# A vision-transformer tower on one core: where the first stage turns its tokens, normalises its probabilities, ranks its rows and saves its pair weights

## The chip, the cores and the metric

The kernel runs on one core of a Trainium2 chip. A core has five engines with queues of their own: TensorE (PE in the profile; its weight loads are shown as PEld), VectorE (DVE), ScalarE (ACT), GpSimd (POOL) and SyncE (SP), which here only issues transfers. They wait for one another through semaphores. The metric is the device time of the kernel in microseconds (us), as a median of several runs. A profile shows one execution.

## The reference

The input is 128 images of 3 x 224 x 224. Each image becomes 196 patch tokens of 64 values and a class token, 197 tokens. Then follow attention and a mixture of experts:

```
h = concat(cls_tok, patches(x) @ W.T + b)          # 128 x 197 x 64
h = h + attn(layernorm(h), Wq, Wk)                 # one head; the values are the normed tokens
n = layernorm(h); xn = layernorm(n) * gamma + beta
logits = xn @ Wr + br                              # 8 experts
top_vals, top_idx = top_k(logits, 2); w = softmax(top_vals)
y = sum over the 2 experts of w * (gelu(xn @ W1[e] + b1[e]) @ W2[e] + b2[e])   # exact gelu
h = h + y
```

Everything is in float32.

## The kernel before

**Tiling.** Four images form a quad. Two images lie on the two halves of the 128 partitions (64 values each), two beside each other along the columns: a tile of 128 x 394. There are 32 quads. For the first 24 (`SPARSE`) the tokens are sorted by their pair of experts and computed in blocks of 128 rows that share a pair; for the last 8 (`DENSE`) all eight experts are computed for every token.

**First stage.** A loop over steps t from -2 to 33, written out for each engine (`step`). Three quads are in work in step t: quad t+2 is embedded from pixels (`embedding`, in four parts of 24 chunks in all, L455), quad t+1 gets its first layer norm and its products z (L593, `qk_block`), and quad t goes through attention: scores (L468), maxima on DVE (L1141), exponentials on ACT (`exps`, L740), reciprocals of the row sums on DVE (`reciprocals`, L1146), normalisation of the probabilities (`normalize`: on ACT at L749 for q = 1 and 2, on DVE at L1151 for q = 0 and 3), their transposes on PE (`transpose_probs`, L480), copies out of the bank (`take_probsT`, L756 and L1158) and the product with the tokens (`weigh`, L493). The variance of the first norm is formed on PE (L582, L583), its logarithm and exponential on ACT (L789, L796), and the normed tile xn on DVE (L1193); z follows on PE. Quad t-1 is finished: if it is one of the 24, PE turns its tokens into rows (`turn_rows`, L504) in the bank that also holds the variance (`var_bank`), ACT copies them out (L779) between the two exponentials of q = 1, and PE forms the raw logits (`raw_logits`, L527 and L529) in the bank of the centred tile, after ACT has copied that tile out (xc1, L793). If it is one of the last 8, PE forms its second variance (L510) and normed logits (L537).

**Ranking.** Four quads are a batch; six batches of the 24 quads are ranked. `ROUTE_START` is the step in which batch 0 begins, 6 in this kernel; each batch takes four steps (phases 0 to 3), and DVE does its 31 small operations (`place`) in four slots of each step (`route`). Phase 0 needs the row scales from ACT (`row_scales`, two small activations, at the end of the step before). In phase 2 slot 0 holds the comparison with all pairs (L992) and slot 1 the pair count (L996), and PE forms the ranks at the end of the step (`rank_rows`, L546 and L549). Phase 3 forms the target rows (L1019, L1023). In the step after the last batch, `count_blocks` makes the table of blocks in 12 operations. POOL scatters the rows of a quad with eight indirect transfers (L1375), beginning `BATCH` = 4 steps behind `ROUTE_START`. The dense tokens are ranked by `choice` in steps 29 to 33.

**SP's queue.** SP issues in the written order. It loads quad u (2.35 MB, L314) when the embedding of quad u-2 is done. From u = 2 on, each load is followed by one lot of pair weights (`save_pairs`, five transfers, L340, the first lots the largest; eight lots), and the first lot stands behind a wait for the setup of the experts, a save of padding rows (L347) and a wait for the pair biases from POOL. After the last load SP waits for the table of blocks (L357), then writes 28 lots of padding whose places it reads from the table (L359, L360), then the table, and then the dense tokens' weights, which DVE has turned (`turn_weights`, L930): `save_weights` (L372), `spread_weights` (L379). Then come the waits for all scatters and the loads of the second stage's blocks.

**Second stage.** 176 sorted blocks and 64 turns of a dense expert are interleaved; SP loads each block's rows and pair weights (L385 to L388), POOL scatters the results (L1400).

Of the kernel before, what the change touches and what calls it, by code (L numbers as in the profile page):

```python
# [5 lines left out]
def vit_block_program(nc, x, tok_w, columns, wq, wk, w1, b1, wr, br, w2, b2, mats, priority, tables, ranks, pads,  # L6
# [9 lines left out]
    ACT = mybir.ActivationFunctionType  # L16
    AX = mybir.AxisListType

    P = 128
# [4 lines left out]
    T = 2 * N  # L24
    D = P // 2
    E = w1.shape[1]
# [28 lines left out]
    HALF_NB = NB // 2  # L55
    PAIR_COLS = pair_weights.shape[2]
    SLOTS = 24
    ROUND = 2.0 ** 23

    ctx = ExitStack()  # L60
    with ctx:
# [6 lines left out]
        def wait(engine, semaphore, count):  # L68
            if count > 0:
                engine.wait_ge(semaphore, count)  # L70
# [42 lines left out]
        def h1_of(u):  # L113
            return h1_store[:, u % BATCH if u < SPARSE else BATCH + u - SPARSE, :]
# [112 lines left out]

        ROUTE_START = BATCH + 2  # L230
        DENSE_START = SPARSE + BATCH + 1

        def sorting(t):
# [11 lines left out]
        def last_quad(count):  # L245
            return min(count, NQ)
# [61 lines left out]
        with nc.Block() as block:  # L308

            @block.sync  # L310
            def _(sp):
# [17 lines left out]
                def save_pairs(i, first_row, others):  # L329


                    count = others.stop - others.start
                    to = pair_weights[first_row:first_row + count, :, :].rearrange("c p h -> p c h")
                    lo = w1_gamma[0:D, i, :].unsqueeze(1).to_broadcast([D, count, P])
                    w2_lo = w2_sb[:, i, :].unsqueeze(1).to_broadcast([P, count, D])
                    pair = FIRST_PAIR[i] + others.start - i - 1
                    for dst, src in ((to[0:D, :, 0:P], lo), (to[D:P, :, 0:P], w1_gamma[D:P, others, :]),
                                     (to[:, :, P:P + D], w2_lo), (to[:, :, P + D:2 * P], w2_sb[:, others, :]),
                                     (to[:, :, 2 * P:PAIR_COLS], pair_bias[:, pair:pair + count, :])):
                        sp.dma_start(dst, src).then_inc(pairs_saved, 16)  # L340

                for u in range(2, NQ):
                    load(u, u % 2)
                    i = u - 2
                    if i == 0:
                        sp.wait_ge(setup_vec, SETUP_ALL)
                        sp.dma_start(sorted_rows[PAIRS * CAP:PAIRS * CAP + PAIRS * P, :], pads[PAIRS * P:2 * PAIRS * P, :])\  # L347
                            .then_inc(pads_saved, 16)
                        sp.wait_ge(pair_bias_ready, 4 * (E - 1))
                    if i < E - 1:  # L350
                        save_pairs(i, FIRST_PAIR[i], slice(i + 1, E))
                    elif i == E - 1:

                        save_pairs(E - 2, PAIRS, slice(E - 1, E))


                sp.wait_ge(table_vec, TABLE_VEC)  # L357
# [64 lines left out]
            def _(pe):  # L422
# [14 lines left out]
                def step(t, p, has):  # L437
# [47 lines left out]
                    def weigh(k):  # L485
                        for half in range(2):
                            pe.wait_ge(pT_ready[half], 2 * t + k + 1)
                        if k == 0:
                            pe.wait_ge(xnT_ready, t + 1)
                            wait(pe, h1_ready, t)  # L490
                        for jc in range(2):
                            for half in range(2):
                                last = nc.tensor.matmul(pv_bank[D * half:D * half + D, k * N:k * N + N],  # L493
                                                        xnT[p][0:ROWS[jc], k, jc, D * half:D * half + D],
                                                        probsT[half][0:ROWS[jc], jc, :],
                                                        start=(jc == 0), stop=(jc == 1))
                        last.then_inc(pv_done, 1)

                    def turn_rows():
                        pe.wait_ge(h1_ready, t)  # L500
                        wait(pe, xnT_ready, last_quad(t + 1))
                        for n in range(CHUNKS):
                            s = (n // 2) * N + START[n % 2]
                            last = nc.tensor.transpose(var_bank[0:C, n * P:n * P + P], h1_of(t - 1)[:, s:s + C], identity)  # L504
                        last.then_inc(hT_done, 1)

                    def second_variance():
# [4 lines left out]
                            .then_inc(var2_done, 1)  # L512

                    def variance_taken():
                        if not ln2:
                            return
                        if rows_of:
                            pe.wait_ge(hT_taken, t)
                        else:
                            pe.wait_ge(log2_ready, t - SPARSE)  # L520

                    def raw_logits():
# [187 lines left out]
            def _(act):  # L710
# [4 lines left out]
                def exponent():  # L715
                    nc.scalar.activation(exp_gap[:, :], gap[:, :], ACT.Exp, scale=-1.0).then_inc(exp_gap_ready, 1)
# [11 lines left out]
                def step(t, p, has):  # L728
# [5 lines left out]
                    def exps(q, chunks=(0, 1)):  # L734
                        half = q % 2
                        if chunks[0] == 0:
                            act.wait_ge(nmax_ready, 4 * t + q + 1)
                            wait(act, pT_done, 4 * t + q - 1)
                        for c in chunks:
                            last = nc.scalar.activation(probs[half][:, c, :], s_bank[half][0:C, c * N:c * N + N],  # L740
                                                        ACT.Exp, bias=nmax[:, q, c:c + 1],
                                                        accum_out=psums[:, q, c:c + 1])
                        if c == 1:
                            last.then_inc(exp_done, 1)

                    def normalize(q):
                        act.wait_ge(rsum_ready, 4 * t + q + 1)
                        for c in range(2):
                            last = nc.scalar.activation(probs[q % 2][:, c, :], probs[q % 2][:, c, :], ACT.Copy,  # L749
                                                        scale=rsums[:, q, c:c + 1])  # L750
                        last.then_inc(probs_ready[q % 2], 1)
# [10 lines left out]
                    if dense_phase == 3:  # L762
                        act.wait_ge(dense_vec, DENSE_VEC * dense_batch + 12)
                        exponent()
                    if att:
                        exps(0)
                    if ln1:
# [5 lines left out]
                        exps(1)  # L773
                    if att and ln1:
                        exps(1, (0,))
                    if ln2:
                        if t - 1 < SPARSE:
                            act.wait_ge(hT_done, t)
                            nc.scalar.copy(rows_all[:, t - 1, :, 0:D], var_bank[0:C, :].rearrange("p (m d) -> p m d", d=D))\  # L779
                                .then_inc(hT_taken, 1)  # L780
                        else:
                            act.wait_ge(var2_done, t - SPARSE)
                            nc.scalar.activation(stat2[:, :], var_bank[:, 0:T], ACT.Ln, bias=eps2[:, :], scale=1.0 + EPS)\
                                .then_inc(log2_ready, 1)
                    if att and ln1:
                        exps(1, (1,))
                    if ln1:
                        act.wait_ge(var1_done, t + 2)
                        nc.scalar.activation(stat1[:, :], var_bank[:, 0:T], ACT.Ln, bias=eps1[:, :])\  # L789
                            .then_inc(log1_ready, 1)  # L790
                    if ln1:
                        wait(act, xc2_ready, t)
                        nc.scalar.copy(xc1[o][:, :], xc_bank[:, 0:T]).then_inc(xc1_ready, 1)  # L793
                    if ln1:
                        act.wait_ge(log1_ready, t + 2)
                        nc.scalar.activation(stat1[:, :], stat1[:, :], ACT.Exp, scale=-0.5)\  # L796
                            .then_inc(rstd1_ready, 1)
                    if att:
                        normalize(1)
                    if ln2 and t - 1 >= SPARSE:  # L800
                        act.wait_ge(log2_ready, t - SPARSE)
                        nc.scalar.activation(stat2[:, :], stat2[:, :], ACT.Exp, scale=-0.5)\
                            .then_inc(rstd2_ready, 1)
                    if att:
                        take_probsT(0)
                    if att:
                        exps(2)
                        exps(3)
                        normalize(2)
                    if dense_phase is None:  # L810
                        act.wait_ge(dense_vec, DENSE_VEC * dense_batch + 12)
                        exponent()
                    if att:
                        take_probsT(2)
                    if t % BATCH == 1 and 0 <= t // BATCH - 1 < SORTED_BATCHES:
                        row_scales(t // BATCH - 1)
                    if emb:
                        act.wait_ge(tok_done, t + 3)
                        wait(act, h_kept, t + 1)
# [689 lines left out]
```

## Time and profile before

| | |
|---|---|
| median of 3 runs | 968.42 us (967.5 to 969.31) |
| the profiled execution | 968.87 us, span of the core 967.0 us |
| PE busy | 728.8 us, 75% of the span |
| DVE busy | 628.2 us, 65% |
| ACT busy | 537.8 us, 56% |
| POOL busy | 424.0 us, 44% |
| mean granted TensorE clock | 0.903 of full speed |

Busy shares are averages over stages with different limits. The first stage lasts until about 514 us by its last z product and the second begins with SP's block loads at 571 us. PE's matmuls are pipelined, so consecutive rows overlap. A row of a timeline is one instruction or several of one line merged; the bracket at its end tells how long the engine was idle before it and which instruction ended the wait.

### The profile page before, as it was taken

The page shows a single profiled execution, that of the slowest core. Times are in us where ns is not written, and L with a number is a line of the kernel's source. Part 1 is how long each engine was busy: PE and PEld are TensorE (multiplying, and loading weights), DVE is VectorE, ACT ScalarE, POOL GpSimd, SP SyncE. Part 2 cuts the span into 40 slices and gives each one's busy share as a digit, 9 for nine tenths or more (in the row PEclk, how much of TensorE's full clock was granted, in tenths as well). Part 3 has the DMA queues.
Part 4 walks back from the last instruction along what each step waited for, and adds up shares of the span by engine and source line. Part 5 has one row for each costly group of instructions (what it writes and reads, how often), then busy time and mean ns, then how long its engine had stood idle before and what let it go on. Part 6 is the DMA issues. An engine that isn't in the chain of part 4 may idle for free.

```text
span 967.0 us, 19001 instructions
## 1 busy us (share of the span) xinstructions
PE 728.8 (75%) x5538; PEld 442.7 (46%) x5538; DVE 628.2 (65%) x1980; ACT 537.8 (56%) x1654; POOL 424.0 (44%) x474
## 2 busy tenths in 40 slices
PE   5878998989899898989877107766868676666772
PEld 2445554655555554545545004434545344344441
DVE  1535667777777777778786305775857666575773
ACT  1446656565666657566665105664747565655562
POOL 0200000175665756667657600453535444453545
PEclk8889999999999999999996558997979797989896
DMA  9898544445354554535301283346465555646430
GB/s 362 164 228 221 211 143 164 171 146 212 117 215 138 192 177 152 199 132 211 120 11 39 42 166 91 103 105 160 113 155 123 144 134 135 145 126 157 109 96 28
DMA packets 97769, 141.50 MB, mean 146 GB/s; under 512 B 51571, under 2 KB 87539, under 8 KB 93683
## 3 DMA queue, kind: packets, MB, share of 16 engines
q1 hardware_dynamic: 85891, 129.29, 46.5%
q0 software_dynamic: 11776, 11.00, 3.9%
q8 instruction: 46, 0.75, 0.3%
q14 instruction: 56, 0.46, 0.2%
HBM read 123.60 MB, written 18.55 MB: 147 GB/s over the span
## 4 chain that ended last, share of the span: by engine, by line
PE 40%; SPq 36%; issue 10%; ACT 6%; DVE 4%; DMA 3%; POOL 1%; POOLq 0%; ACTq 0%; DVEq 0%
PE psum L455 13%; SPq L385 13%; SPq L388 9%; SPq L386 8%; PE psum L480 6%; PE psum L493 5%; PE psum L593 3%; ACT probs L749 2%; DMA xt<-x_in 2%; PE psum L468 2%; ACT stat L789 2%; SPq L360 2%; PE psum L527 2%; PE psum L529 2%; PE psum L504 2%
## 5 line engine op out<-in xcount | busy, mean ns | idle before, releaser
L1400 POOL DMA_INDIRECT out_sorted<-sorted_result,block_rows x176 | 172.6, 981 | 235.1 <-DVE sorted_result L1280 211.7
L1375 POOL DMA_INDIRECT sorted_rows<-rows_all,row_at x192 | 199.1, 1037 | 62.0 <-issue 60.4
L455 PE MATMUL psum<-xt,tok_w_sb 128*64 128x392 f32 x768 | 157.7, 522 | 13.6 <-DMA xt<-x_in 13.6
L656 PE MATMUL psum<-mats_sb,normed 128*128 128x128 f32 x176 | 36.1, 315 | 146.3 <-DVE normed L1297 146.2
L1387 POOL TENSOR_TENSOR h_store<-hidden_hi,hidden_lo 128x394 f32<-128x394 f32 x32 | 32.8, 1025 | 225.8 <-DVE hidden_lo L1239 172.1
L851 ACT ACTIVATE pair_gelu<-psum,block_pair 128x128 f32<-128x128 f32 x352 | 97.7, 374 | 48.8 <-PE psum L668 48.4
L740 ACT ACTIVATE probs<-psum,nmax 99x197 f32<-99x197 f32 x256 | 109.0, 433 | 26.3 <-DVE nmax L1141 25.6
L1287 DVE BATCH_NORM_STATS2 stats<-block_rows 128x6 f32<-128x64 f32 x176 | 38.7, 220 | 110.7 <-DMA block_pair<-pair_weights 110.7
L656 PEld LDWEIGHTS psum<-mats_sb,normed 128*128 128x128 f32 x176 | 20.2, 154 | 188.0 <-issue 188.0
L843 ACT COPY normed_T<-psum 128x256 f32<-128x256 f32 (+1 forms) x64 | 30.0, 469 | 129.8 <-PE psum L656 129.5
L480 PE MATMUL psum<-mats_sb,probs 99*99 99x99 f32 x512 | 69.6, 271 | 41.3 <-ACT probs L749 41.2
L480 PEld LDWEIGHTS psum<-mats_sb,probs 99*99 99x99 f32 x512 | 53.5, 171 | 90.5 <-ACT probs L749 52.8
L1141 DVE TENSOR_REDUCE nmax<-psum 99x2 f32<-99x394 f32 x128 | 69.0, 559 | 29.1 <-PE psum L468 28.7
L455 PEld LDWEIGHTS psum<-xt,tok_w_sb 128*64 128x64 f32 x768 | 48.9, 140 | 61.0 <-issue 45.7
L1158 DVE COPY probsT<-psum 99x394 f32<-99x394 f32 x64 | 36.4, 568 | 59.8 <-PE psum L480 59.8
L1297 DVE TENSOR_SCALAR normed<-block_rows,mean_var 128x128 f32<-128x128 f32 x176 | 65.1, 370 | 6.6 <-DVE mean_var L1291 0.2
L668 PE MATMUL psum<-normed_T,block_pair 64*128 64x128 f32 x352 | 65.8, 326 | 0.0
L666 PE MATMUL psum<-normed_T,block_pair 64*128 64x128 f32 x352 | 65.8, 326 | 0.0
L836 ACT ACTIVATE gelu<-psum,b_full 128x788 f32<-128x788 f32 x64 | 60.6, 947 | 1.4 <-PE psum L639 1.4
L639 PE MATMUL psum<-xn_store,w_gamma 64*128 64x394 f32 x256 | 61.3, 560 | 0.0
L468 PE MATMUL psum<-xn,z 64*99 64x197 f32 x512 | 59.9, 354 | 0.0
L493 PE MATMUL psum<-probsT,xnT 98*64 98x197 f32 (+1 forms) x512 | 59.0, 352 | 1.0 <-issue 0.7
(181 smaller groups left out, 1630.8 us busy)
## 6 DMA issues: line engine op xcount, KB each, us to landing
xt<-x_in SPq DMA_DIRECT2D x31, 2352.0 KB
block_pair<-pair_weights SPq DMA_DIRECT2D x176, 129.5 KB, 2.1
wb<-w_rows SPq DMA_DIRECT2D x16, 788.0 KB, 10.0
block_rows<-sorted_rows SPq DMA_DIRECT2D x176, 34.0 KB, 1.7
sorted_rows<-rows_all,row_at POOLq DMA_INDIRECT x192
out_sorted<-sorted_result,block_rows POOLq DMA_INDIRECT x176, 2.5
xt<-x_in SPq DMA_DIRECT2D x3, 784.0 KB, 5.9
out_dense<-result SPq DMA_DIRECT2D x8, 197.0 KB, 10.2
```

The costliest lines, as they stand in the source:

```text
L385: at = sp.value_load(block_table[0:1, b:b + 1], min_val=0, max_val=PAIRS * CAP_BLOCKS + PAIRS - 1)
L386: sp.dma_start(block_rows[s][:, :], sorted_rows[bass.ds(at * P, P), :]).then_inc(block_loaded[s], 16)
L388: sp.dma_start(block_pair[s][:, :], weights).then_inc(block_loaded[s], 16)
L455: last = nc.tensor.matmul(tok_bank[D * half:D * half + D, 0:2 * PATCHES], tok_w_sb[:, c, :], xt[p][:, c, half, :], start=(c == 0), stop=(c ...
L468: last = nc.tensor.matmul(s_bank[half][0:C, c * N:c * N + N], z[p][a:b, s:s + C], xn[p][a:b, k * N:k * N + N], start=True, stop=True)
L480: last = nc.tensor.transpose(pT_bank[half][0:C, o0:o0 + C], probs[half][:, ic, START[jc]:START[jc] + C], identity[0:C, 0:C])
L493: last = nc.tensor.matmul(pv_bank[D * half:D * half + D, k * N:k * N + N], xnT[p][0:ROWS[jc], k, jc, D * half:D * half + D], probsT[half][ ...
L740: last = nc.scalar.activation(probs[half][:, c, :], s_bank[half][0:C, c * N:c * N + N], ACT.Exp, bias=nmax[:, q, c:c + 1], accum_out=psums ...
L851: last = nc.scalar.activation(pair_gelu[k % 2][:, n, h, :], bank[:, n, :], ACT.Gelu, bias=bias[:, 2 * P + h:2 * P + h + 1])
L1141: nc.vector.tensor_reduce(nmax[:, q, :], s_bank[half][0:C, 0:T].rearrange("p (c n) -> p c n", c=2), axis=AX.X, op=ALU.max, negate=True).th ...
L1375: nc.gpsimd.indirect_dma_start(sorted_rows, bass.IndirectOffsetOnAxis(row_at[:, u // BATCH, r:r + 1], 0), rows_all[:, u, m, :], None).then ...
L1400: nc.gpsimd.indirect_dma_start(out_sorted, bass.IndirectOffsetOnAxis(block_rows[s][:, ID:ID + 1].bitcast(u32), 0), sorted_result[s][:, :], ...
```

## The change

1. `turn_rows` writes the turned tokens into the bank of the attention product (`pv_bank`) in place of `var_bank`. PE's wait for the copy out of it moves from the variance to the first `weigh` of the step.
2. On ACT the copy of the turned tokens (`rows_all`) leaves its place between the two exponentials of q = 1 and follows `take_probsT(0)`. `normalize(1)` goes ahead of the logarithm of the variance. The copy xc1 leaves its place between logarithm and exponential and follows `normalize(2)`, with a wait for xn.
3. `ROUTE_START` is 5 in place of 6; `row_scales` goes to the beginning of a batch's phase 0. With it the table of blocks and the scatters come one step earlier.
4. On SP the pair weights are saved from u = 6 on, behind every second load, and the padding rows with the last lot.

```diff
+    SAVE_START = 6
...
-        ROUTE_START = BATCH + 2
+        ROUTE_START = BATCH + 1
...
                 for u in range(2, NQ):
                     load(u, u % 2)
-                    i = u - 2
+                    i, odd = divmod(u - SAVE_START, 2)
+                    if odd:
+                        continue
                     if i == 0:
                         sp.wait_ge(setup_vec, SETUP_ALL)
+                        sp.wait_ge(pair_bias_ready, 4 * (E - 1))
+                    if 0 <= i < E - 1:
+                        save_pairs(i, FIRST_PAIR[i], slice(i + 1, E))
+                    elif i == E - 1:
+
+                        save_pairs(E - 2, PAIRS, slice(E - 1, E))
                         sp.dma_start(sorted_rows[PAIRS * CAP:PAIRS * CAP + PAIRS * P, :], pads[PAIRS * P:2 * PAIRS * P, :])\
                             .then_inc(pads_saved, 16)
-                        sp.wait_ge(pair_bias_ready, 4 * (E - 1))
...
                             wait(pe, h1_ready, t)
+                            wait(pe, hT_taken, min(t, SPARSE))
...
-                        wait(pe, xnT_ready, last_quad(t + 1))
                         for n in range(CHUNKS):
                             s = (n // 2) * N + START[n % 2]
-                            last = nc.tensor.transpose(var_bank[0:C, n * P:n * P + P], h1_of(t - 1)[:, s:s + C], identity)
+                            last = nc.tensor.transpose(pv_bank[0:C, n * P:n * P + P], h1_of(t - 1)[:, s:s + C], identity)
...
+                    if phase == 0:
+                        row_scales(batch)
...
                     if att and ln1:
                         exps(1, (1,))
+                    if att:
+                        normalize(1)
                     if ln1:
                         act.wait_ge(var1_done, t + 2)
                         nc.scalar.activation(stat1[:, :], var_bank[:, 0:T], ACT.Ln, bias=eps1[:, :])\
                             .then_inc(log1_ready, 1)
-                    if ln1:
-                        wait(act, xc2_ready, t)
-                        nc.scalar.copy(xc1[o][:, :], xc_bank[:, 0:T]).then_inc(xc1_ready, 1)
-                    if ln1:
...
-                    if att:
-                        normalize(1)
...
                     if att:
                         take_probsT(0)
+                    if ln2 and t - 1 < SPARSE:
+                        act.wait_ge(hT_done, t)
+                        nc.scalar.copy(rows_all[:, t - 1, :, 0:D], pv_bank[0:C, :].rearrange("p (m d) -> p m d", d=D))\
+                            .then_inc(hT_taken, 1)
                     if att:
                         exps(2)
                         exps(3)
                         normalize(2)
+                    if ln1:
+                        act.wait_ge(xn_ready, t + 2)
+                        wait(act, xc2_ready, t)
+                        nc.scalar.copy(xc1[o][:, :], xc_bank[:, 0:T]).then_inc(xc1_ready, 1)
```

## Rows read from the trace of the kernel before

**Rows 1.** Page, chain of work that ended last, by engine

```profile
PE 40%; SPq 36%; issue 10%; ACT 6%; DVE 4%; DMA 3%; POOL 1%; POOLq 0%; ACTq 0%; DVEq 0%
```

**Rows 2.** Stretches: length, each engine's busy us, clock, DMA share, GB/s

```profile
54.00:424.00 370.00, 337.88 (x2490) 204.34 (x2488) 261.73 (x669) 226.17 (x726) 152.72 (x167) 1.00 0.53 175
```

**Rows 3.** Waits: who waited for whom, total us, times, longest us

```profile
PE psum L480 <- ACT probs L749: 41.2, 32, 1.3
...
PE psum L455 <- DMA xt<-x_in: 13.6, 2, 6.9
```

**Rows 4.** Timeline of step 10, phase 0: start us, us, instruction; ACT, DVE, PE

```profile
194.90 0.61 ACT L779 COPY rows_all<-psum 99x512 f32<-99x512 f32 x1
...
196.56 0.59 ACT L789 ACTIVATE stat<-psum,eps 128x394 f32<-128x394 f32 x1 [0.64 <-PE psum L583]
...
197.42 0.54 ACT L796 ACTIVATE stat<-stat 128x394 f32<-128x394 f32 x1
197.85 0.80 ACT L749 ACTIVATE probs<-probs,rsums 99x197 f32<-99x197 f32 x2
198.55 0.48 ACT L756 COPY probsT<-psum 99x394 f32<-99x394 f32 x1
...
196.01 0.16 DVE L1146 RECIPROCAL rsums<-psums 99x2 f32<-99x2 f32 x1
...
197.99 0.57 DVE L1193 TENSOR_TENSOR xn<-psum,stat 128x394 f32<-128x394 f32 x1
...
196.46 0.91 PE L468 MATMUL psum<-xn,z 64*99 64x197 f32 x8
198.71 0.59 PE L480 MATMUL psum<-mats_sb,probs 99*99 99x99 f32 x4 [1.34 <-ACT probs L749]
...
200.03 0.93 PE L593 MATMUL psum<-xn,qk_block 128*128 128x394 f32 x2
```

**Rows 5.** Timeline of step 12, phase 2: second reciprocals and z

```profile
227.59 0.15 DVE L1146 RECIPROCAL rsums<-psums 99x2 f32<-99x2 f32 x1
...
230.46 0.93 PE L593 MATMUL psum<-xn,qk_block 128*128 128x394 f32 x2
```

**Rows 6.** Timeline of step 13, phase 3: second reciprocals and z

```profile
243.37 0.15 DVE L1146 RECIPROCAL rsums<-psums 99x2 f32<-99x2 f32 x1
...
246.70 0.93 PE L593 MATMUL psum<-xn,qk_block 128*128 128x394 f32 x2
```

**Rows 7.** Timeline of step 28, phase 2 beside dense tokens

```profile
475.97 0.15 DVE L1146 RECIPROCAL rsums<-psums 99x2 f32<-99x2 f32 x1
...
479.08 0.93 PE L593 MATMUL psum<-xn,qk_block 128*128 128x394 f32 x2
```

**Rows 8.** Timeline of the start: SP's load, PE's embeddings and z

```profile
24.31 6.49 PE L455 MATMUL psum<-xt,tok_w_sb 128*64 128x392 f32 x24
...
37.71 1.00 SPq L314 DMA_DIRECT2D xt<-x_in  x1
...
39.40 0.93 PE L593 MATMUL psum<-xn,qk_block 128*128 128x394 f32 x2
...
53.11 2.88 PE L455 MATMUL psum<-xt,tok_w_sb 128*64 128x392 f32 x8 [6.72 <-DMA xt<-x_in]
...
62.02 0.93 PE L593 MATMUL psum<-xn,qk_block 128*128 128x394 f32 x2
...
77.24 0.93 PE L593 MATMUL psum<-xn,qk_block 128*128 128x394 f32 x2
```

**Rows 9.** Timeline of the turn to the second stage: DVE and SP

```profile
514.39 0.32 DVE L1071 CAST pad_at<-pair_next 1x28 int32<-1x28 f32 x1
...
515.72 35.84 SPq L360 DMA_DIRECT2D sorted_rows<-pads_in  x28
...
544.69 0.44 DVE L930 STREAM_TRANSPOSE w_turned<-w_tok 128x256 f32<-128x256 f32 x1
...
552.29 3.64 SPq L372 DMA_DIRECT2D w_rows<-w_turned  x8
```

More of the change, by code:

```diff
@@ L343, in _ @@
                     load(u, u % 2)
-                    i = u - 2
+                    i, odd = divmod(u - SAVE_START, 2)
+                    if odd:
+                        continue
                     if i == 0:
                         sp.wait_ge(setup_vec, SETUP_ALL)
-                        sp.dma_start(sorted_rows[PAIRS * CAP:PAIRS * CAP + PAIRS * P, :], pads[PAIRS * P:2 * PAIRS * P, :])\
-                            .then_inc(pads_saved, 16)
                         sp.wait_ge(pair_bias_ready, 4 * (E - 1))
-                    if i < E - 1:
+                    if 0 <= i < E - 1:
                         save_pairs(i, FIRST_PAIR[i], slice(i + 1, E))
@@ L354, in _ @@
                         save_pairs(E - 2, PAIRS, slice(E - 1, E))
+                        sp.dma_start(sorted_rows[PAIRS * CAP:PAIRS * CAP + PAIRS * P, :], pads[PAIRS * P:2 * PAIRS * P, :])\
+                            .then_inc(pads_saved, 16)
                 sp.wait_ge(table_vec, TABLE_VEC)
@@ L514, in variance_taken @@
                     def variance_taken():
[L515 to L519, printed above, removed]
+                        if ln2 and not rows_of:
                             pe.wait_ge(log2_ready, t - SPARSE)
@@ L775, in step @@
                         exps(1, (0,))
[L776 to L784, printed above, removed]
+                    if ln2 and t - 1 >= SPARSE:
+                        act.wait_ge(var2_done, t - SPARSE)
+                        nc.scalar.activation(stat2[:, :], var_bank[:, 0:T], ACT.Ln, bias=eps2[:, :], scale=1.0 + EPS)\
+                            .then_inc(log2_ready, 1)
                     if att and ln1:
                         exps(1, (1,))
+                    if att:
+                        normalize(1)
                     if ln1:
@@ L814, in step @@
                         take_probsT(2)
-                    if t % BATCH == 1 and 0 <= t // BATCH - 1 < SORTED_BATCHES:
-                        row_scales(t // BATCH - 1)
                     if emb:
```

## The prediction

> **What bounds the kernel now.** The chain of waits on the page comes first: followed back from the last instruction, 40% of the span is PE and 36% SP's issue queue [rows 1]. The stretches say where: from 54 to 424 us PE is busy for 337.9 of 370 us at a granted clock of 1.00 [rows 2]. So in the first stage what PE doesn't wait for costs nothing, and each of its gaps costs its full length. The second stage is issued by SP in a fixed order and begins when SP comes to it; the change edits nothing in it, so an earlier start moves it as a whole.
>
> The list of waits names two large gaps of PE [rows 3]: the probability transposes at L480 wait 41.2 us for the normalisation at L749, 32 times, and the embedding at L455 waits 13.6 us for pixels, twice, of which the longer at the very start is no part of the change. One routed step (t=10) shows how the first arises [rows 4]. PE starts its second scores at 196.46 and is done with them 0.91 us later; the transposes of the second head begin at 198.71, after 1.34 us of nothing. Meanwhile ACT takes the logarithm (196.56), a copy, the exponential (197.42) and only then the normalisation (197.85). Its input, the reciprocal row sums, was begun at 196.01. The normalisation is late by its place in ACT's order, not by its data.
>
> **A formula for one step.** I count from the start of the product L593 (z) as it is now, 200.03. Let r be the start of the second reciprocals; here r = 196.01 - 200.03 = -4.02. With normalisation first, ACT begins it at r + 0.19 (0.16 reciprocal, 0.03 to arrive). It holds ACT for 0.70 (197.85 to 198.55) and is finished after 0.80, so the transposes can start at r + 1.03, but not before the scores end at 196.46 + 0.91, that is -2.66. The logarithm starts at r + 0.89, but not before its variance is there (196.56, -3.47). From its start: 0.62 to the exponential (0.59 and 0.03), 0.57 to the product xn (0.54 and 0.03), 0.57 and 0.03 more to z, 1.79 in all. From the transposes to z PE has 1.32 us of its own work (198.71 to 200.03). The new z is the later of log + 1.79 and transposes + 1.32 [rows 4].
>
> - Phases 0 and 1 of a batch: log at -3.13, z at -1.34; transposes at -2.66, z at -1.34. Gain 1.34, the whole gap. I read phase 1 as phase 0, both having two short ranking operations in that slot.
> - Steps without ranking (now t=0 to 5, then t=0 to 4): the reciprocals start as early or earlier, gain 1.34.
> - Phase 2, whose slot holds the long pair count: r = 227.59 - 230.46 = -2.87. Log at -1.98, z at -0.19. Gain 0.19: the wait for DVE takes the place of the wait for ACT [rows 5].
> - Phase 3: r = 243.37 - 246.70 = -3.33. Log at -2.44, z at -0.65. Gain 0.65 [rows 6].
> - Phase 2 beside a dense token step (t=28): r = 475.97 - 479.08 = -3.11. Gain 0.43 [rows 7].
>
> **What the moved pieces cost.** The copy of the turned tokens leaves its place between the two exponentials of head 1, where it took up to 0.61 us of ACT (194.90); that only makes the second reciprocals' input earlier. It now follows the first copy of transposed probabilities, and weigh(0) waits for it. In phase 0 it ends at about log -3.13 + 0.62 + 0.43 (197.42 to 197.85) + 0.4 + 0.61 = -1.1, and weigh(0), which comes behind z, 0.93 wide on PE, wants it at -1.34 + 0.93 = -0.4: nothing. In phase 2 it ends at +0.1 against 0.7: nothing. If that cover went, each further microsecond would be paid once in each of 24 steps. The two heads' exponentials behind it start up to 1.0 later in phase 2 than now, yet PE still has z, weigh(0) and the last part of the embedding, some 3 us, before it asks for the third head. The copy xc1 (0.4 on ACT), behind the third normalisation, is asked for by the logits only after two more transposes and the turn of xn: nothing; bounded from 0 to 0.5 us a step. The turn itself into the other bank waits only for what DVE finished before: nothing. The row scales, now ahead of the first exponentials in phase 0, are two activations of 32 columns where the logarithm of rows 4 has 394 and takes 0.59 us, beside a wait for DVE's maxima: between 0 and 1.2 in six steps, nearer to 0 by their width; I take 0.
>
> **The start.** Now z to z is 62.02 - 39.40 = 22.62 us over t=0 to 1 and 77.24 - 62.02 = 15.22 a step later: 7.40 too much. PE waits 6.72 us at 53.11 for the pixels of quad 3, and the first embedding part after it takes 2.88 us for eight products. SP issued that load only at 37.71, behind the padding rows, a wait for the pair biases and the first five pair saves [rows 8]. With the saves from the seventh quad on, the load goes when quad 1's embedding is done (24.31 + 6.49 = 30.80), with no save in front or beside it. It has 15 us to land; the other loads of this size meet a step of 15.2 without a stall. Gain 7.40, bounds 0 and 7.40; I take 7.4.
>
> **The turn to the second stage.** The table of blocks is finished at 514.39 + 0.32 in step 30; SP then writes 28 padding lots one by one from 515.72 for 35.84 us, and only at 552.29 saves the dense tokens' weights, which DVE had turned at 544.69 + 0.44 = 545.13 [rows 9]. SP is late by 7.16. With ranking from the fifth step the table is made in step 29. One step is about 15 us [rows 8], so the padding ends some 7 us ahead of the turned weights (15.2 less 7.16, less the 1.2 that the last two steps gain) instead of 7.16 behind. Gain 7.1, what is late next being DVE's last dense choice. POOL's scatters move a step ahead with it, and DVE's work of one step is only spread over other steps: the table's two long operations come into step 29 and leave step 30.
>
> **The sum.** Start 7.4; five steps without ranking 5 x 1.34 = 6.7; five batches of 1.34 + 1.34 + 0.19 + 0.65 = 3.52, 17.6; the last batch beside dense tokens 1.34 + 1.34 + 0.43 + 0.65 = 3.8; step 29, now with the table, 0.2; step 30, freed of it, 1.0 (estimate between 0 and 2). First stage 36.7. With the turn, 43.8. The profiled execution took 968.87 us (span 967.0): 925.1. The median of the runs, 968.42, lies 0.45 lower: **924.6 us**. With each cost at its worse end inside this mechanism (xc1 0.2 a step over 30 steps, row scales 0.1 over six, nothing at step 30) it is 932; with phases 2 and 3 better than read, 918.
>
> **Rivals.**
> - *DVE is late in every routed step.* If phases 0, 1 and 3 behaved like phase 2, 26 steps would bring 0.19: 7.4 + 6.7 + 4.9 + 1.0 + 7.1 = 27.1, 941.3. For it: xn and PE meet within 0.01 us in phase 0 by my formula. Against: row 196.01 is 0.5 ahead of the logarithm. Chance 0.12.
> - *The start of the second stage doesn't move by itself* (SP or POOL late in another place): 36.7 alone, 931.7. Against: SP has nothing else to issue between the last pixels and the table. Chance 0.10.
> - *The saves starve later pixels.* The first two lots, the largest, now go behind the loads of quads 6 and 8 and in front of those of quads 7 and 9; two stalls like today's cost 14.8, 939.4. Against: in the old order the later lots, one a step, left the step at 15.22 as soon as quad 3 was over [rows 8], and now every second step is free. Chance 0.08. The Trainium skill, DMA: Bandwidth & Descriptors (Queues, rings and completion order), says that an engine consumes one ring's descriptors in ring order; by it a load does wait behind a save issued before it. The row at 53.11 agrees so far that the load issued at 37.71 behind the first lot was not there for 15.4 us.
> - *The stall at the start stays* (the load is late by bandwidth): 932.0. Chance 0.03.
> - *Slower: the turned tokens' copy holds PE.* weigh(0) now waits for an ACT copy behind the logarithm, exponential and a probability copy. It decides from a slip of 0.6 us on (phase 2's margin) and makes the kernel slower when it slips by 0.6 + 43.8/24 = 2.4 us a step. At 3 us: 24 x 2.4 = 57.6, 982. Against: no ACT operation of the step is longer than 0.80. Chance 0.04.
>
> **How the numbers follow.** The forecast has 0.63, with its own range 918 to 932. The range for 8 in 10 runs from 914, below which the rows give no reserve, to 940, leaving out the first rival and the slower one. A measurement of this kernel tells 0.2%, some 2 us, from no change. Every case but the last is faster: faster 0.94, same 0.02, slower 0.04.
>
> **What would show it.** L480 waits for L749 under 10 us in place of 41.2, nearly all in phases 2 and 3, and L593 for xn in the same steps; plain steps are 13.9 long. L455 waits for pixels once. The first weights are saved at once behind the turn on DVE, with SP waiting. Wrong would be: waits of L493 for the copy of turned tokens, waits of L527 for xc1, a second pixel stall, or a first stage that is not about 37 us shorter.

## The result and the profile after

The changed kernel took 927.91 us (925.16 to 929.96 in 4 runs) where the kernel before took 968.31: a ratio of 0.958, 95% interval 0.955 to 0.961. In a later session the ratio was 0.959 (0.956 to 0.962). The profiled execution took 925.16 us, its span is 923.4; predicted for it was 925.1. It is the shortest of the four: the median lies 3.3 above the forecast of 924.6. The ratios leave out the single execution in a slow state (1637.59 us at a clock of 0.467, of the kernel with the later saves).

In the changed kernel's chain of waits PE's share fell from 40% to 35% and DVE's rose from 4% [rows 1] to:

```profile
PE 35%; SPq 34%; DVE 14%; issue 10%; ACT 5%; DMA 1%; POOL 0%; POOLq 0%; DVEq 0%; ACTq 0%
```

The list of waits (who waited for whom: total us, times, longest us) tells the same by name. It answers [rows 3], where PE lost 41.2 us at the transposes and waited twice for pixels:

```profile
ACT probs L748 <- DVE rsums L1144: 27.0, 30, 1.9
...
PE psum L483 <- ACT probs L748: 9.2, 14, 1.1
...
PE psum L458 <- DMA xt<-x_in: 6.9, 1, 6.9
...
PE psum L592 <- DVE xn L1191: 6.0, 15, 1.8
```

PE's wait for the normalisation (now L748) is down to 9.2 us, 14 times: in phases 2 and 3 of the first five batches, in phase 2 of the sixth, in step 29 with the table (1.1, the longest), and in the last two attention steps. In its place ACT waits 27.0 us for DVE's reciprocals. The list has no wait of PE for the turned tokens' copy or for xc1, and only the first wait for pixels is left.

The next two fences are timelines of the changed kernel (start us, us, engine, line, instruction; the bracket is the idle time before it and its releaser). First step 9, phase 0 of a batch; it answers [rows 4]:

```profile
164.35 0.81 ACT L748 ACTIVATE probs<-probs,rsums 99x197 f32<-99x197 f32 x2 [0.76 <-DVE rsums L1144]
165.06 0.57 ACT L787 ACTIVATE stat<-psum,eps 128x394 f32<-128x394 f32 x1
165.66 0.53 ACT L790 ACTIVATE stat<-stat 128x394 f32<-128x394 f32 x1
...
166.47 0.59 ACT L800 COPY rows_all<-psum 99x512 f32<-99x512 f32 x1
...
164.61 0.91 PE L471 MATMUL psum<-xn,z 64*99 64x197 f32 x8
165.45 0.59 PE L483 MATMUL psum<-mats_sb,probs 99*99 99x99 f32 x4
165.97 0.88 PE L458 MATMUL psum<-xt,tok_w_sb 128*64 128x392 f32 x4
166.85 0.93 PE L592 MATMUL psum<-xn,qk_block 128*128 128x394 f32 x2
```

The normalisation stands ahead of the logarithm, and none of PE's four rows has a bracket: the gap of 1.34 us is gone. Now step 11, phase 2, beside [rows 5]:

```profile
191.12 0.23 ACT L739 ACTIVATION_READ_ACCUMULATOR probs<-psum,nmax 99x1 f32 x1
193.25 0.81 ACT L748 ACTIVATE probs<-probs,rsums 99x197 f32<-99x197 f32 x2 [1.90 <-DVE rsums L1144]
193.96 0.57 ACT L787 ACTIVATE stat<-psum,eps 128x394 f32<-128x394 f32 x1
...
191.34 1.80 DVE L994 TENSOR_REDUCE pair_count<-pair_room 99x112 f32<-99x896 f32 x1
193.07 0.15 DVE L1144 RECIPROCAL rsums<-psums 99x2 f32<-99x2 f32 x1
...
194.11 0.59 PE L483 MATMUL psum<-mats_sb,probs 99*99 99x99 f32 x4 [0.84 <-ACT probs L748]
194.63 0.88 PE L458 MATMUL psum<-xt,tok_w_sb 128*64 128x392 f32 x4
195.75 0.93 PE L592 MATMUL psum<-xn,qk_block 128*128 128x394 f32 x2 [0.24 <-DVE xn L1191]
```

The exponentials that feed the reciprocals end by 191.35, yet the reciprocals start at 193.07, behind the pair count's 1.80 us. ACT stands idle for 1.90, and PE waits 0.84 at the transposes and 0.24 at z. Below, z4 is the start of the z product of step 4, and so on. From z to z it is 13.88, 13.88, 15.02 and 15.59 us in the four steps of this batch (z starts at 152.97, 166.85, 180.73, 195.75 and 211.34), against 15.22 three times and 16.24 before; a step without ranking takes 13.82.

The turn to the second stage, beside [rows 9], on SP and DVE:

```profile
466.02 36.36 SPq L363 DMA_DIRECT2D sorted_rows<-pads_in  x28
502.42 0.58 SPq L364 DMA_DIRECT2D block_table<-block_row  x1
508.53 3.64 SPq L375 DMA_DIRECT2D w_rows<-w_turned  x8
...
526.40 0.38 SPq L389 DMA_DIRECT2D block_rows<-sorted_rows  x1
...
508.01 0.44 DVE L928 STREAM_TRANSPOSE w_turned<-w_tok 128x256 f32<-128x256 f32 x1
```

SP now waits for DVE's turn (508.01) instead of coming 7.16 us behind it. The first block is loaded at 526.40, before at 571.21; the second stage then takes 397.0 us, before 395.8.

### The profile page after: what moved, and what is told of

Same layout as the page of the kernel before. It is cut to its first block, busy times and chain, and to the rows that moved or that the text cites. A ratio compares the mean times of both kernels' runs of the same rounds, so it can differ in the third digit from the quotient of the medians.

```text
span 923.4 us, 18984 instructions
## 1 busy us (share of the span) xinstructions
PE 731.5 (79%) x5538; PEld 444.8 (48%) x5538; DVE 627.0 (68%) x1980; ACT 539.4 (58%) x1654; POOL 422.5 (46%) x474
## 4 chain that ended last, share of the span: by engine, by line
PE 35%; SPq 34%; DVE 14%; issue 10%; ACT 5%; DMA 1%; POOL 0%; POOLq 0%; DVEq 0%; ACTq 0%
SPq L388 14%; PE psum L458 10%; SPq L391 9%; SPq L389 8%; PE psum L497 5%; PE psum L483 5%; PE psum L592 3%; PE psum L471 2%; DVE nmax L1139 2%; PE psum L526 2%; PE psum L528 2%; ACT probs L748 2%; PE psum L607 2%; DVE xc L1243 1%; SPq L375 1%
## 5 line engine op out<-in xcount | busy, mean ns | idle before, releaser
L1385 POOL TENSOR_TENSOR h_store<-hidden_hi,hidden_lo 128x394 f32<-128x394 f32 x32 | 32.8, 1026 | 174.7 <-DVE hidden_lo L1237 129.8
L748 ACT ACTIVATE probs<-probs,rsums 99x197 f32<-99x197 f32 x128 | 51.5, 453 | 28.9 <-DVE rsums L1144 27.0
L638 PE MATMUL psum<-xn_store,w_gamma 64*128 64x394 f32 x256 | 63.5, 578 | 0.0
L677 PEld LDWEIGHTS psum<-pair_gelu,block_pair 128*64 128x64 f32 x704 | 41.1, 148 | 42.8 <-issue 41.6
```

## The experiments

Times are medians; each set is compared with runs of the kernel before in the same session. First the four parts of the change, each alone on the kernel before (964.13 us there).

**The turn in the other bank alone.**

```diff
+                            wait(pe, hT_taken, min(t, SPARSE))
...
-                            last = nc.tensor.transpose(var_bank[0:C, n * P:n * P + P], h1_of(t - 1)[:, s:s + C], identity)
+                            last = nc.tensor.transpose(pv_bank[0:C, n * P:n * P + P], h1_of(t - 1)[:, s:s + C], identity)
...
                     if att:
                         take_probsT(0)
+                    if ln2 and t - 1 < SPARSE:
+                        act.wait_ge(hT_done, t)
+                        nc.scalar.copy(rows_all[:, t - 1, :, 0:D], pv_bank[0:C, :].rearrange("p (m d) -> p m d", d=D))\
+                            .then_inc(hT_taken, 1)
...
```

> The kernel before with the tokens turned in the other bank and their copy behind the first probability copy alone. Theory: the reciprocals come up to 0.46 us earlier, but the normalisation stays behind logarithm and exponential: 0, 968. Rival (the copy holds the chain): 0.46 in 24 steps, 11 less, 957.

963.94 us, ratio 0.9995 (0.997 to 1.002). From z4 to z24 it needs 308.6 us, the kernel before 308.8. By itself this part is worth nothing that these runs can tell, and beside the other order on ACT neither: from z4 to z30 the kernel with the normalisation first and the old bank takes 383.2 us, and the one that has the other bank too and still ranks from the sixth step 383.5 (both below).

**The later pair saves alone.**

```diff
+    SAVE_START = 6
...
-                    i = u - 2
+                    i, odd = divmod(u - SAVE_START, 2)
+                    if odd:
+                        continue
...
```

> The kernel before with the later saves of pair weights alone. Theory (the terms of the forecast add): the pixel stall of 6.72 us and its slow embedding part go, 7.4 us less, 961; L455 waits for pixels once. Rival (bandwidth or the clock keeps the stall): under 2 us less, 967.

959.02 us, ratio 0.996 (0.993 to 0.998): 4.1 us by the ratio, 5.1 between the medians, not 7.4. The stall is gone; PE's waits for pixels in this kernel are one:

```profile
PE psum L458 <- DMA xt<-x_in: 7.0, 1, 7.0
```

and from z0 to z1 it takes 14.29 us. So 14.29, not the 15.22 of a later step, is this step without a stall (PE forms no raw logits in it yet). The stall that the early saves cause is then 22.62 - 14.29 = 8.3 us in the profile of before, but 21.35 - 14.29 = 7.1 and 19.64 - 14.29 = 5.4 in the two other profiled executions with the old saves and the old order of ACT. Its size changes from execution to execution. Whether the late issue of that load or the saves ahead of it in SP's queue made it, no run separates.

**The ranking from the fifth step alone.**

```diff
-        ROUTE_START = BATCH + 2
+        ROUTE_START = BATCH + 1
...
```

> The kernel before with the ranking from the fifth step alone (row scales ahead of the first exponentials). Theory: nothing in the steps, since the normalisation is late on ACT in every phase; the padding is written before the dense weights are turned, 7.1 us, and step 30 is freed of the table, 1.0: 8.1 less, 960. SP then waits for the turn on DVE (L930). Rival (the start of the second stage hangs on DVE, POOL or the step with the table in it): 0 to 2 less, 967.

955.79 us, ratio 0.992 (0.989 to 0.996): 7.4 us against 8.1 expected. The weights are saved 33.3 us behind the last z, before 41.6.

**The normalisation first alone** (with xc1 moved).

```diff
+                    if att:
+                        normalize(1)
                     if ln1:
                         act.wait_ge(var1_done, t + 2)
...
-                        wait(act, xc2_ready, t)
-                        nc.scalar.copy(xc1[o][:, :], xc_bank[:, 0:T]).then_inc(xc1_ready, 1)
...
-                    if att:
-                        normalize(1)
...
+                    if ln1:
+                        act.wait_ge(xn_ready, t + 2)
+                        wait(act, xc2_ready, t)
+                        nc.scalar.copy(xc1[o][:, :], xc_bank[:, 0:T]).then_inc(xc1_ready, 1)
```

> The kernel before with the normalisation ahead of the logarithm and xc1 behind the third normalisation, the turned tokens staying in the variance's bank and their copy between the exponentials. Theory: the place in ACT's order alone makes the gap; 1.34 in each step without ranking (step 0's is eaten by the pixel stall) and in phases 0 and 1, 0.19 in phase 2, 0.65 in phase 3: 28 less, 940. Rival (the copy between the exponentials holds the reciprocals, so the other bank is needed for it): half of that, 954.

939.81 us, ratio 0.975 (0.971 to 0.979): 24 us, expected 28. The routed steps have the expected lengths (13.88, 13.88, 15.04, 15.60). Some of what is missing lies at the end: steps 24 to 30 take 106.8 us here and 103.9 in the changed kernel. Steps 24 and 25 are phases 2 and 3 here and take 32.5 us (15.04 and 15.60 earlier); there they are phases 3 and 0 and take 30.2. Step 30, which makes the table here, takes 15.64 against 13.64 and 14.33 in the two profiles of the changed kernel. The rival (the other bank is needed for it) falls. The four parts give 36 us one by one and 40 together.

**The changed kernel with the ranking from the sixth step again**, and **the changed kernel itself once more**, in one session (966.13 us before).

```diff
-        ROUTE_START = BATCH + 1
+        ROUTE_START = BATCH + 2
...
```

> The changed kernel with the ranking from the sixth step again (row scales at the end of the step before), the other three parts kept. By the sum of the prediction it loses what the turn and step 30 gave: 7.1 + 1.0, less 0.2 for step 29, so about 8 us more than the changed kernel; the 28 lots of padding would end some 7 us behind the turned weights. Rival (the parts help one another, since the four single edits gave 35.5 us together and the whole 40.5): over 11 us more than the changed kernel. Second rival (the earlier ranking only shifts DVE's load): within 3 us.

> The changed kernel a second time, so that it stands in one session beside the two others. Every theory expects the ratio of 0.958 to the kernel before again, within a per cent. In detail: step periods of 13.9, 13.9, 15.0 and 15.6 us in phases 0 to 3, as in its first profile, since they follow from the order of the instructions. What may differ is the gap between the first two z products (12.9 us without a stall for pixels) and the 13 us behind the last z product (33 or 36.5 us to the turned weights, by the granted clock).

931.7 us (ratio 0.964, 0.961 to 0.966) against 926.75: 4.9 us more, between 8 and "within 3". The profiles split it. The first stage, z4 to z30, is 383.5 us long against 381.2 and 380.5 in the two profiles of the changed kernel: 2.3 to 3.0 more, not 0.8, in the same steps 24 to 30 as in the run before this one. And behind z30 the profiled execution needs 41.6 us to the first save, where the changed kernel's two need 33.6 and 33.4. That is 8 us by itself. But of the kernels that differ from the changed one in a single place (next runs) two needed 37.0 in their profiles and the late ranking slot 33.4 and 36.5; the section on the hardware shows what it goes with. Against 37.0 the part is worth 4.6. With the 2.3 to 3.0 of the first stage that makes some 7 or some 11 us, and the 4.9 of the medians lies below both. The two profiles can't settle it: they lie 14.9 us apart in span, as the execution profiled here is the longest of seven (937.36) and the changed kernel's second is nearly the shortest of six (922.46). So a gain of about 5 us is measured, and why it is not more stays open.

**xc1 back between logarithm and exponential**, all else as changed; this run, the first with the late ranking slot and the two on SP's order stand against 975.1 us before.

```diff
                             .then_inc(log1_ready, 1)
+                        wait(act, xc2_ready, t)
+                        nc.scalar.copy(xc1[o][:, :], xc_bank[:, 0:T]).then_inc(xc1_ready, 1)
...
```

> The changed kernel with the copy xc1 back between the logarithm and the exponential. Theory (the formula): the exponential starts 0.86 after the logarithm in place of 0.62, so z is 0.24 later in every routed step, 25 times, and not in the plain ones: 6 us more than the changed kernel, 934. Rival (ACT has room there, the copy is free in either place): within 1 us of the changed kernel, 928.

936.15 us, ratio 0.959 (0.958 to 0.961). That is the ratio of the changed kernel in its own sessions, and the changed kernel was not run in this one, so the times don't show the 6 us; the steps do. Each routed step is 0.25 us longer (14.14, 14.12, 15.28, 15.84), a plain step 13.8 as in the changed kernel; z4 to z30 takes 388.2 us against 380.5 and 381.2. The timeline of step 9 in this kernel shows why:

```profile
164.69 0.57 ACT L787 ACTIVATE stat<-psum,eps 128x394 f32<-128x394 f32 x1
165.16 0.47 ACT L790 COPY xc<-psum 128x394 f32<-128x394 f32 x1
165.53 0.54 ACT L792 ACTIVATE stat<-stat 128x394 f32<-128x394 f32 x1
...
166.72 0.93 PE L592 MATMUL psum<-xn,qk_block 128*128 128x394 f32 x2 [0.26 <-DVE xn L1189]
```

The exponential starts 0.84 behind the logarithm instead of 0.60 (step 9 above), and PE waits 0.26 for xn: the step had no slack at this place, as the formula said of phase 0.

**DVE's second ranking slot behind the second reciprocals**, all else as changed, to see whether the reciprocals are what is late.

```diff
-                    route(1)
                     if att:
                         reciprocals(1)
+                    route(1)
```

> The changed kernel with DVE's second slot of ranking behind the second reciprocals in place of ahead of them. Theory (DVE's reciprocals are what is left late in phases 2 and 3): phase 2 gains 1.34 - 0.19 = 1.15 and phase 3 0.69, six batches, 11 us, and about 1 in step 29: 12 less than the changed kernel, 916. Rival (the waits there come from ACT or from DVE as a whole being full): under 3 less, or more by the later maxima, 925 to 931.

914.55 us, ratio 0.938 (0.936 to 0.939). Beside the changed kernel in one session:

> The changed kernel with DVE's second ranking slot behind the second reciprocals, a second time, beside the changed kernel itself. Theory (what is late in phases 2 and 3 is DVE's reciprocals, by 1.15 and 1.75 us a step): 12 us less than the changed kernel in the same session, all of it between the fourth and the thirtieth z product. Rival (the 914.55 us of its first run came from another chip or session): within 3 us of the changed kernel.

909.95 us against 926.75 (ratios 0.943, 0.939 to 0.947, and 0.959, 0.956 to 0.962). The medians lie 16.8 apart, 12 were expected. Of the two profiles' difference of 14.7 us in span, 13.6 lie between z4 and z30. Step 11 in this kernel, phase 2:

```profile
185.78 0.81 ACT L748 ACTIVATE probs<-probs,rsums 99x197 f32<-99x197 f32 x2 [0.23 <-DVE rsums L1144]
...
185.58 0.17 DVE L1144 RECIPROCAL rsums<-psums 99x2 f32<-99x2 f32 x1
185.67 1.79 DVE L994 TENSOR_REDUCE pair_count<-pair_room 99x112 f32<-99x896 f32 x1
...
187.43 0.59 PE L483 MATMUL psum<-mats_sb,probs 99*99 99x99 f32 x4
...
188.75 0.93 PE L592 MATMUL psum<-xn,qk_block 128*128 128x394 f32 x2
```

The same two DVE rows as above in the other order, and no bracket at PE. The steps of a batch are 13.82 three times and 14.78 with the ranks. The reciprocals behind the ranking slot were what held phases 2 and 3: in phase 2 they stood behind the pair count, in phase 3 behind a reduction of 1.08 us (`row_sum`, L1021). How full PE now is shows in the stretches from z1 to z24 of the kernel before, the changed one and this one (length; busy us of PE, PEld, DVE, ACT, POOL; clock, DMA share, GB/s; one row from each):

```profile
62.02:416.50 354.48, 323.70 (x2389) 195.85 (x2387) 255.03 (x650) 219.28 (x705) 150.39 (x165) 1.00 0.52 176
```

```profile
53.00:386.60 333.60, 324.70 (x2399) 196.63 (x2397) 256.87 (x658) 219.52 (x705) 158.43 (x172) 1.00 0.60 192
```

```profile
49.60:372.60 323.00, 322.87 (x2399) 196.71 (x2397) 257.38 (x658) 222.80 (x706) 156.08 (x172) 1.00 0.61 198
```

PE's work is the same in all three, 323 to 325 us. Beside it stood 31 us of gaps, then 9, and now none: this version beats both kernels, and in this stretch another order of the same work has next to nothing left to gain by these rows, in which a busy PE need not be at its peak.

**The first blocks ahead of the second batch of weights**, on the changed kernel, and on the one just told.

```diff
                 spread_weights(0)
-                spread_weights(1)
-                save_weights(1)
...
                 for k in range(AHEAD):
                     for b in group(k):
                         load_block(b)
+                spread_weights(1)
+                save_weights(1)
```

> The changed kernel with SP's order at the turn altered: the first eight blocks' loads go ahead of the second wide weights (spread_weights(1)) and the second batch's saves. Theory (the second stage is issued by SP in order, and moves with the first block load): the first block load comes some 9 us earlier (the 9 us of saves behind the wide loads), 8 to 10 less than the changed kernel, 919. Rival (SP only does the same issues in another order, and the second stage ends with the same sum of issues): within 2 us, 928.

> The two last edits together. If both theories hold they add, one lying in the first stage and one at the turn: 21 less than the changed kernel, 907. If both rivals hold, 926 to 930.

925.4 us (ratio 0.948, 0.946 to 0.950; no run of the changed kernel stands beside it) and 913.53 (0.937, 0.935 to 0.939, against 0.938 without this edit). SP's queue in the first of them:

```profile
510.52 3.64 SPq L375 DMA_DIRECT2D w_rows<-w_turned  x8
515.26 1.36 SPq L382 DMA_DIRECT2D wb<-w_rows  x2
519.88 0.39 SPq L389 DMA_DIRECT2D block_rows<-sorted_rows  x1
...
534.29 1.27 SPq L382 DMA_DIRECT2D wb<-w_rows  x2
```

The first block comes 9.4 us behind the first save instead of 17.9, but the second stage is longer from there: 404.4 us, and 405.4 in the kernel with both edits. In the changed kernel it was 397.0; in the two other kernels run beside them (xc1 back, late slot) 399.8 and 399.7. So of some 8.5 us earlier 4.6 to 7.4 are given back. On the better kernel the two medians lie 1 us apart, inside their intervals, so the theory of 8 to 10 us falls. The ratio of 0.948, against 0.958 and 0.959 of the changed kernel, does not save it: between sessions the ratio of one kernel, the late slot's, moved from 0.938 to 0.943. Whether nothing is gained, as the rival says, or some 1 to 4 us, these runs do not show.

## Why the prediction was right, and where it was not

Its steps against the two profiles, in us gained:

| stretch | predicted | measured |
|---|---|---|
| start to z0 | 1.34 | -0.72 |
| z0 to z1 (stall and one step) | 8.74 | 9.74 |
| z1 to z4, three plain steps | 4.02 | 4.20 |
| z4 to z30 | 22.6 | 22.50 |
| z30 to the first save | 7.1 | 8.04 |
| start of the first save | 43.8 | 43.76 |
| first save to the end | 0 | -0.16 |

That the profiled execution met its sum so closely is luck: the misses at the start (-2.06), at the stall (+1.00) and at the turn (+0.94) cancel.

- **The formula for a step** held where it was made: 13.88, 13.88, 15.02 and 15.59 us are the old periods less 1.34, 1.34, 0.2 and 0.65. From z8 to z20 the gain per batch is 3.52, 3.46 and 3.46, predicted 3.52. That normalisation would wait for DVE next, in phases 2 and 3 alone, is shown by the bracket of 1.90 and by the kernel in which it goes. Phase 0 takes 13.88 to 13.94, so the row scales, taken at 0, cost next to nothing. The first rival (DVE late in every routed step) falls with phases 0 and 1. xc1 and the logarithm's chain meeting PE without slack in phase 0 is shown too, at 0.25 us a step.
- **The start was mis-sized.** I compared the stalled step with 15.22, a later one; without a stall it is 14.29, so the term was 8.3 in that profile, above the bound of 7.40 that I gave it. And it is no constant: 8.3, 7.1 and 5.4 in three executions, and 4 to 5 by the runs of that edit alone. In the profile the extra 1.0 makes up for half of what the next point lost.
- **The setup was taken as fixed and was not.** z0 came 0.72 later where it should have come 1.34 earlier. Sixteen small products of the setup took 3.57 us against 1.94, and 2.5 us were lost ahead of the first z. In the changed kernel's second profile they took 2.05, and z0 came at 36.7 in place of 40.1. So it is the execution, not the change, and it goes with the granted clock, as the last section shows.
- **The turn** went as told, with SP idle ahead of the turned weights. Its 8.04 holds where the clock stays high for longer; against the 36.5 to 37.0 of other executions it would be some 5, and 7.1 lies between.
- **The early start of the second stage was kept whole**; the rival "it doesn't move" falls. The rivals of starved pixels and of a stall that stays fall with the single wait for pixels. By the Trainium skill, DMA: Bandwidth & Descriptors (Queues, rings and completion order), an engine consumes the descriptors of one ring in ring order, so that a load would wait behind a save ahead of it. If it does so here, PE does not feel it: with a save ahead of every second load the list shows no further wait of PE for pixels. The slower rival falls, as no wait of L497 for the copy is listed.
- **The parts do not add as I let them.** I gave the ranking 0.8 us inside the first stage. Alone it loses 0.7 there (403.7 us from z4 to z30 against 403.0); behind the other parts it gains 2.3 to 3.0. The normalisation alone was worth 24, not 28. The whole came out since both were counted together.
- That "the rows give no reserve" below 914 us was true of this change, not of the kernel: one DVE line put later gave 910.

## What to carry to other kernels

Where a short operation that the bounding engine waits for stands behind longer ones in an in-order queue, work out, step by step, when its data are ready and what is late next once it is moved; here the same fault sat on ACT (the normalisation) and then on DVE (the reciprocals behind the ranking slot), and the second was in the rows already. Size a stall against the same step without it, not against a later one, and look at more than one execution before giving it a tenth of a microsecond. An earlier first transfer need not bring an earlier end: here at least half of what it gained was given back further down.

## What the hardware showed

The end of the first stage has more than one length, and it goes with the granted TensorE clock. These are the 13 us behind the last z in the changed kernel, and in the one with the ranking from the sixth step (columns as above; the clock is the third number from the right):

```profile
474.94:488.00 13.06, 9.44 (x66) 6.72 (x68) 9.96 (x27) 9.11 (x32) 10.02 (x11) 0.84 0.21 49
```

```profile
477.80:490.80 13.00, 11.06 (x50) 7.33 (x52) 9.62 (x30) 6.19 (x24) 10.26 (x10) 0.50 0.15 38
```

At 0.84 the turned weights are there 33.1 us behind the last z, at 0.50 (1.2 of 2.4 GHz) 36.6. Of the profiled executions those at 0.76 and 0.84 took 32.8 to 34.0 (five), one at 0.59 took 35.9, and those at 0.50 took 36.5 to 36.6 (seven). In this execution of the changed kernel PE had run at 1.00 until then; what precedes the fall is seen in its own rows on PE:

```profile
480.30 0.91 PE L471 MATMUL psum<-xn,z 64*99 64x197 f32 x8
483.27 0.45 PE L513 MATMUL psum<-sq_hi,mean_r 128*128 128x394 f32 x1 [2.06 <-DVE sq_lo L1171]
483.57 0.34 PE L514 MATMUL psum<-sq_lo,mean_r 128*128 128x394 f32 x1
483.84 1.64 PE L471 MATMUL psum<-xn,z 64*99 64x197 f32 x8
```

Eight scores take 0.91 us, PE idles for 2.06, and a moment later the same eight take 1.64. From z1 to z30 PE has gaps of more than 1.1 us only in the last steps. But a gap alone does not tell: one of 1.51 us, a step earlier, stands in both profiles of the changed kernel (before the same L513, at 470.52 and at 467.15). Behind it the clock stays at 1.00 in the first; in the second it falls to 0.50, comes back and falls again. Why it falls earlier in some executions than in others stays open. It bears on the result: with the ranking from the sixth step SP's padding ends at the same time either way (the first save stands 41.1 to 41.6 us behind z30), so at the turn the earlier ranking gains 8 at the higher clock and 4.6 at the lower.

The setup shows the same at the start. These are its sixteen small products in the kernel before and in the changed one:

```profile
16.28:18.22 1.94, 1.94 (x18) 1.93 (x17) 0.57 (x1) 0.89 (x2) 0.00 (x0) 1.00 0.91 350
```

```profile
17.00:20.57 3.57, 3.57 (x18) 3.55 (x17) 0.57 (x1) 0.89 (x2) 0.00 (x0) 0.50 1.05 393
```

At 1.00 they take 1.94 us and at 0.50 3.57; in the changed kernel's second profile, at 0.91, 2.05.

The length of the second stage, in which no kernel but two changes anything, was 393.0 and 399.7 us in two executions of the same kernel (the late ranking slot, in two sessions). That too was not traced to a cause.
